# Three of five input loads move from SyncE's queue to ScalarE's in a graph layer

**Profile.** How to read it: one execution, slowest core, us unless ns; L and a number is a source line. 1 busy time by engine, 2 the same in 40 slices (tenths; PEclk the granted TensorE clock), 3 DMA queues, 4 the chain that set the end, 5 groups by cost and what they waited for, 6 DMA issues and landing times.

```text
span 393.3 us, 15176 instructions
## 1 busy us (share of the span) xinstructions
PE 379.2 (96%) x7046; PEld 252.0 (64%) x7046; DVE 269.9 (69%) x276; ACT 103.9 (26%) x255; POOL 88.8 (23%) x100
## 2 busy tenths in 40 slices
PE   7989999999999999999999999999999999999991
PEld 6858666556666666666666666666666666565881
DVE  6996544765629494766749394946668492799986
ACT  2122210401340250161026013401610260043332
POOL 2300030303069230304030421403040312030323
PEclk9999999999999999999999999999999999999996
DMA  7999999999993988989898989889898989300003
GB/s 226 331 362 366 387 387 382 387 385 386 385 386 130 345 276 287 319 279 326 269 328 267 297 280 329 285 267 313 277 340 251 339 276 339 112 2 3 5 2 133
DMA packets 61300, 108.63 MB, mean 276 GB/s; under 512 B 2219, under 2 KB 15148, under 8 KB 61238
## 3 DMA queue, kind: packets, MB, share of 16 engines
q1 hardware_dynamic: 60928, 107.52, 79.2%
q10 hardware_dynamic: 310, 0.15, 0.1%
HBM read 106.35 MB, written 1.31 MB: 274 GB/s over the span
## 4 chain that ended last, share of the span: by engine, by line
PE 86%; SPq 8%; DMA 3%; DVE 2%; issue 1%; ACT 0%
PE psum L810 44%; PE psum L764 40%; SPq L340 7%; DMA ring<-in_adj_dram 3%; PE psum L827 1%; PE psum L835 1%; SPq L310 1%; DVE x_all L670 0%; DVE turned L664 0%; DVE h_sums L700 0%; SPq L297 0%; DVE x_all L683 0%; ACT turned L487 0%; ACT y_rep L483 0%; DVE y_rep L674 0%
## 5 line engine op out<-in xcount | busy, mean ns | idle before, releaser
L598 DVE STREAM_TRANSPOSE turned<-ring 128x1280 f32<-128x1280 f32 (+1 forms) x139 | 200.2, 1499 | 70.6 <-PE psum L810 68.6
L764 PE MATMUL psum<-ring,e_all 128*64 128x256 f32 (+2 forms) x1760 | 179.7, 361 | 2.5 <-DMA ring<-in_adj_dram 2.3
L810 PE MATMUL psum<-turned,y_rep 32*64 32x320 f32 (+1 forms) x4448 | 160.5, 434 | 0.6 <-issue 0.5
L764 PEld LDWEIGHTS psum<-ring,e_all 128*64 128x64 f32 x1760 | 118.9, 137 | 64.4 <-issue 12.3
L810 PEld LDWEIGHTS psum<-turned,y_rep 32*64 32x64 f32 x4448 | 97.8, 132 | 58.5 <-issue 10.6
L380 POOL TENSOR_TENSOR h_sums<-h_new,h_sums 128x320 f32<-128x320 f32 (+1 forms) x72 | 61.4, 885 | 274.9 <-ACT h_new L448 274.9
L435 ACT COPY y_rep<-y_own 32x256 f32<-32x256 f32 (+2 forms) x152 | 59.5, 391 | 87.2 <-DVE y_own L608 85.4
L448 ACT COPY h_new<-psum 128x320 f32<-128x320 f32 (+1 forms) x72 | 29.3, 434 | 165.1 <-PE psum L810 145.8
L608 DVE STREAM_TRANSPOSE y_own<-psum 128x256 f32<-128x256 f32 (+2 forms) x11 | 4.6, 418 | 42.5 <-PE psum L764 42.5
L598 DVE STREAM_TRANSPOSE ring<-ring 128x1024 f32<-128x1024 f32 (+1 forms) x21 | 26.6, 1331 | 0.1
L810 PE MATMUL psum<-ring,y_rep 32*64 32x256 f32 (+1 forms) x672 | 21.1, 401 | 0.0
(11 more groups left out here) (57 smaller groups left out, 77.9 us busy)
## 6 DMA issues: line engine op xcount, KB each, us to landing
ring<-in_adj_dram SPq DMA_DIRECT2D x90, 1024.0 KB, 6.8
ring<-in_adj_dram SPq DMA_DIRECT2D x10, 640.0 KB, 10.2
ring<-in_adj_dram SPq DMA_DIRECT2D x10, 384.0 KB, 7.3
x_all<-in_x_dram SPq DMA_DIRECT2D x5, 256.0 KB, 6.2
out_dram<-x_all SPq DMA_DIRECT2D x2, 384.0 KB, 2.6
out_dram<-x_all SPq DMA_DIRECT2D x2, 256.0 KB, 2.2
ring<-in_constants_dram ACTq DMA_DIRECT2D x1, 96.0 KB, 3.2
ring<-in_weights_dram ACTq DMA_DIRECT2D x1, 32.0 KB, 2.9
```

Of the source, the lines that this page charges most:

```text
L598: nc.vector.transpose(slot(b, k).rearrange("p (m t i) -> p t m i", i=Q, m=GA), of.rearrange("p t (m j) -> p t m j", j=Q)).then_inc(t_ready, 1)
L764: mm = pe.matmul(y_ps(b)[D * c:D * (c + 1), 0:cols], e_all[:, t * D:(t + 1) * D], panels(b)[:, t, cols * c:cols * (c + 1)], start=(t == 0) ...
L810: mm = pe.matmul(h_ps(b, chunk)[g][D * h:D * (h + 1), 0:cols], y_rep[b % 2][rows, m * D:(m + 1) * D], by_half[rows, i, h], start=(m == 0 a ...
```

**Timings so far.**

| | before |
|---|---|
| median of 3 runs | 394.33 us (393.74 to 394.76) |
| the profiled execution | 395.1 us, its span 393.3 us |
| mean granted clock of TensorE | 0.992 |
| PE busy (TensorE matmul) | 379.2 us, 96% of the span |
| VectorE busy | 269.9 us, 69% |
| ScalarE busy | 103.9 us, 26% |
| HBM over the span | 274 GB/s; 344 GB/s in the first 60 us |
| waits of PE for DMA in the first 60 us | 2.3 us for adj in four waits, 1.1 us for x in two |

**Reference program.**

```python
u = par_u[0] * par_u[1] * (diag_u[:, None] * ego_u @ W_u) + ego_u
i = par_i[0] * par_i[1] * (diag_i[:, None] * ego_i @ W_i) + ego_i
e = jnp.concatenate([u, i], axis=0)
h = adj @ (adj.T @ e)
out = layernorm(h) * ln_gamma + ln_beta + x
return layernorm(x + out)
```

**Modification.** Loads 2, 3 and 4 of x leave SyncE's queue, where each followed a load of the first block of adj. ScalarE issues the three in a row, after its copy for load 0 and ahead of that for load 1. Loads 0 and 1 stay where they were.

```diff
+        def load_x(engine, k):
+            engine.dma_start(x_by_load[:, 2 * k:2 * k + 2], x_rows[:, 2 * k:2 * k + 2]).then_inc(x_in[k], 16)
...
         @block.sync
         def _(sp):
-            def load_x(k):
-                sp.dma_start(x_by_load[:, 2 * k:2 * k + 2], x_rows[:, 2 * k:2 * k + 2]).then_inc(x_in[k], 16)
-
-
-            load_x(0)
+            load_x(sp, 0)
             load_w(sp, 1)
-            load_x(1)
+            load_x(sp, 1)
             for b in range(NB):
                 for s in range(NS):
-                    if b == 0 and 1 <= s < NBATCH - 1:
-                        load_x(s + 1)
...
                 nc.scalar.copy(xt_sb[k % 2], xt_ps[k % 2][:, :]).then_inc(xt_ready, 1)
+                if k == 0:
+
+                    for later in range(2, NBATCH):
+                        load_x(act, later)
```

**Predicted.** The prediction took transfers to bound the first 43 us, where the change acts, with added work on ScalarE off the path. It summed 394.33 less about 0.2 to 394.1 us, range 393.2 to 395.5.

**Effect.** The kernel now needs 0.86% more time.

| | before | after |
|---|---|---|
| median | 394.40 us (393.74 to 395.98, 7 runs) | 398.51 us (396.61 to 399.24, 7 runs) |
| ratio | | 1.0086, 95% interval 1.0070 to 1.0101 |
| profiled execution, its span | 395.1 us, 393.3 us | 399.17 us, 397.3 us |
| mean granted clock of TensorE | 0.992 | 0.983 |

The changed kernel is slower: by the ratio 0.86% of 394.40, or 3.4 us (2.8 to 4.0). The medians differ by 4.1 us and the two profiled spans by 4.0 us; the text goes by the ratio for the loss, and by the spans where it reads the timelines.

What follows compares the result with a forecast made beforehand.

Steps and rivals of the forecast that it cites:

- The blocks that land at 24.19 and 42.96 us should hardly move.: TensorE's late waits for adj: same bytes ahead of each block and DMA engines already full, so hardly any shift.
- A gain of 0 to 0.4 us from three issues less on SyncE.: SyncE's queue in the first 43 us: three issues of 0.62 us removed, 1.9 us in all; gain 0 to 0.4 us.
- ScalarE's second copy is held until about 7.5 us, without harm.: ScalarE's copy, started at 6.67 us before, waits behind three issues; VectorE takes its result only after 10 us.
- The third load "no longer queues behind blocks of adj" and lands "between 9 and 10.5 us".: Third load of x, awaited until 9.70 us before: leaves 2 us later, skips adj's queue, expected between 9 and 10.5 us.
- The last piece of e was ready 1.9 us ahead of its block, so x may come a little later.: Last piece of e done at 19.30 us, block of adj at 21.24 us: 1.9 us spare, so later x is harmless.
- Slower by stalled issues and copies of ScalarE, 396.3 us.: Strongest way to slower: ScalarE's issues stall, copies and last x 4 us later, waits hide half; slower given chance 0.16.

**Why the prediction was wrong.**

**What the kernel lost, and to what.** The kernel went from 394.40 to 398.51 us, 0.86% by the ratio of the runs, because the third of the five loads of x came too late for TensorE. Issued at 5.30 us instead of 3.48, behind four loads of adj instead of one, it was there for TensorE at 12.87 us instead of 9.70. TensorE, whose work stands in the order of the program, stood for 3.71 us, and near the end of that its granted clock fell to 0.50 (1.2 GHz), until between 18 and 19 us. With that one load put back in SyncE's queue and the other two left with ScalarE, the kernel took 394.33 us against 394.52 for the kernel before on the same chip.

**The two parts of the loss.** When TensorE was given products of zeros to work on in that wait, the clock stayed at 1.00 and the kernel took 395.83 us. So of the 3.4 us the late load by itself costs some 1.1 us, and the fall of the clock some 2.3 us; the load came 0.76 us earlier in that run's profile, so the clock's part may be as small as 1.5 us. The timelines add up in the same way. TensorE began with the third load 3.17 us later than before. From there to the last piece of e took 11.30 us, where the kernel before took 8.91 and the one with the products of zeros 8.65: 2.4 us more at the lower clock. That makes 5.56 us, of which 1.1 us came back (below); the two spans differ by 4.0 us. The seven executions of the changed kernel fit this: with mean clocks of 0.983 to 0.984 the spans were 396.7 to 397.3 us, with 0.987 396.1, with 0.990 395.9, and with 0.993 394.7. They are no proof by themselves: with the same loads late in SyncE's queue, a span of 397.4 us had a mean clock of 0.990 and one of 396.2 us had 0.983.

**Step by step.**

- *"The blocks that land at 24.19 and 42.96 us should hardly move."* Nearly held, and of no use: in the trace of the changed kernel they land at 23.5 and 42.4 us, 0.5 to 0.6 us earlier, but TensorE came to them so late that it no longer waited for them.
- *A gain of 0 to 0.4 us from three issues less on SyncE.* None could be measured: with the third load of x back and two still moved, the ratio to the kernel before was 0.9992 (0.9981 to 1.0004), and with all three issued by ScalarE at 3.08 us it was 1.0008 (0.9996 to 1.0021). In the one trace these two blocks land 0.8 us earlier than before (23.4 and 42.1 us), in the other as before (24.1 and 42.9 us); from one trace of each it stays open whether the saved issues had a part in that.
- *ScalarE's second copy is held until about 7.5 us, without harm.* Held: 7.37 us, and VectorE took the result at 10.48 us.
- *The third load "no longer queues behind blocks of adj" and lands "between 9 and 10.5 us".* This step failed. A queue of its own did not take the load past what SyncE had issued: no packet of it moved before 9 us, 3.7 us after its issue, and from 10 us on the two queues shared the engines (191 to 214 packets between 11 and 12 us). Where the same loads were put into SyncE's queue behind the same four loads of adj, the third came at 12.33 us and the kernel took 399.02 us. Where ScalarE issued them at 3.08 us, nothing was lost. So it was the place in the order of issues that made it late, not the queue. The Trainium skill states in "DMA: Bandwidth & Descriptors", section "Issuing engines are not separate DMA queues", that DMAs run on the same 16 engines and interleave whichever engine started them, and that only issue time is saved. The trace agrees from 10 us on, as the packets of the two queues show; from 5.30 to 9 us it shows no interleaving.
- *The last piece of e was ready 1.9 us ahead of its block, so x may come a little later.* This failed too. TensorE's wait for that block was the wrong place to read the slack. VectorE starts on the first block of adj right after the last piece of e and then turns y, 4.8 us from the start of the one to the start of the other in the trace before (18.61 to 23.44) and in that after (24.17 to 28.99). So a later last piece of e delays y at once, and only some 0.55 us were spare up to the first product, behind TensorE's wait until 24.19 us, and as much again up to the product with the second block. The third load had little more: TensorE already waited 0.74 us for it before the change, and its turn stands ahead of all the multiplication with the first block. The run with the three issues at 3.08 us shows how much there was: its turn began at 10.53 us instead of 9.70, y was 0.55 us later, and the first product began at 25.43 us in both.
- *Slower by stalled issues and copies of ScalarE, 396.3 us.* Another way than the one that came: three issues took 2.03 us, no stall. It did take up that a late x is hidden only in part, but it priced the delay at the full clock. The clock's fall was in no term of the sum. "TensorE: Matmul & The Clock Gate" in the Trainium skill, section "HAM oscillation — how this bites in real kernels", tells of a kernel whose waits for DMA lower the clock so that the work after each wait starts at half rate. The trace agrees: eight passes of the multiplication by the weights took 2.08 us after the wait and 1.16 us once the clock was back.

**Where some of it came back.** The kernel was 5.55 us behind when y of the first block was turned, and 4.0 us at the end. The waits for adj that TensorE had before, 0.90 us at 24.19 and 0.56 us at 42.96, are no longer there, and each gave back about 0.55 us (5.55, then 5.00, then 4.45 us behind); the first was replaced in part by a wait of 1.83 us for copies of y: from the turning of y to the first product it is 1.44 us now (28.99 to 30.43), and was 1.99 us with the old wait for adj in it (23.44 to 25.43).

**What to carry to other kernels.**

With the DMA engines full, a load arrived about where its place in the order of issues put it, on either queue, so a load that the next engine in line is already waiting for should not be issued much later than before, whichever queue takes it. Read the slack load by load, and on every engine that uses the result: here a turn 0.8 us later did no harm and one 3.2 us later did, while the wait from which the prediction read its slack seemed to leave 1.9 us. And price a longer wait of TensorE with the clock that follows it: here the wait grew by 3.0 us (3.71 less 0.74), and the clock's fall behind it made up an estimated 1.5 to 2.3 of the 3.4 us lost.

**What the runs showed of the hardware that was not expected.**

- A load on a queue that was otherwise empty moved no packet for 3.7 us after its issue at 5.30 us, while the other queue's earlier loads went through; issued at 3.08 us on the same queue, its first packets came between 5 and 6 us, 2.2 us after the issue. From 10 us on the late load had nearly as many packets as the other queue. What holds the late one back is not shown by these runs.
- TensorE stood idle for 3.71 us at a granted clock that fell to 0.50 before its work came and came back between 18 and 19 us. A wait of 0.74 us in the kernel before left it at 1.00.
- In the run with the three issues at 3.08 us, the first two turns of x took 1.09 and 1.11 us, where the kernel before took 0.65 and 0.66, with a granted clock of 1.00 shown for both. It cost nothing there, and the cause stays open.
